# Embedding bags and a residual MLP on one core: weight pieces in quarter DMAs, and one more lent row per sample in one unit of each wide pass

### What does this kernel compute?

```python
pooled = emb_table[x].sum(axis=2)              # 2048 x 26 x 64
feat = pooled.reshape(x.shape[0], -1)          # 2048 x 1664
for w1, b1, w2, b2 in (block 0, block 1, block 2):
    h = relu(feat @ w1 + b1)
    feat = relu(h @ w2 + b2 + feat)
return sigmoid(feat @ lin_w + lin_b)
```

### Which lines change?

Each weight piece is moved by four DMAs (`PARTS`) that split its rows of blocks, spread over the row batches, and the first of the four waits for the slot. A batch is now one band of one unit, with its own register load. In the wide passes unit 0 lends five rows per sample to SP and five to ACT; unit 1 and the narrow passes stay at four. POOL gathers the rest. The lent indices are loaded by ACT with one DMA per pass, unit and field (32) where there were 4.

```diff
-    LENT = (4, 4)
+    LENT = {2: ((5, 5), (4, 4)), 1: ((4, 4),)}
+    PARTS = 4
...
-        def rows_at(engine, f, p, units, q):
-            each = QUARTERS * LENT[f]
-            start = units_before(p, units) * each
+        def rows_at(engine, f, p, units, u, q):
+            start = band_start(p, units, f) + QUARTERS * sum(lent(units, v, f) for v in range(u))
             _, vals = nc.values_load_multi_w_load_instructions(
-                lent_at[f][q:q + 1, bass.ds(start, units * each)], engines=[engine],
+                lent_at[f][q:q + 1, bass.ds(start, QUARTERS * lent(units, u, f))], engines=[engine],
...
-                        for b in range(LENT[f], BAG):
+                        for b in range(lent(units, u, f), BAG):
                             column(shared[:, u, f, :], b, idx, u, col + b).then_inc(pool_landed[u][f], 16)
...
-            for u0, u1, loaded in ((0, WIDE, first_lent_loaded), (WIDE, UNITS, other_lent_loaded)):
-                for f in range(FPC):
-                    act.dma_start(lent_place(f, u0, u1), lent_source(f, u0, u1)).then_inc(loaded, 16)
+            for p, (_, units) in enumerate(ALL_PASSES):
+                for u in range(units):
+                    for f in range(FPC):
+                        act.dma_start(lent_place(p, u, f), lent_source(p, u, f)).then_inc(
+                            other_lent_loaded if p else first_lent_loaded, 16)
...
-                for q in range(BANDS):
-                    at = rows_at(ACT_ENGINE, 1, p, units, q)
-                    for n, (u, j, b) in enumerate(product(range(units), range(QUARTERS), range(LENT[1]))):
+                for q, u in product(range(BANDS), range(units)):
+                    at = rows_at(ACT_ENGINE, 1, p, units, u, q)
+                    for n, (j, b) in enumerate(product(range(QUARTERS), range(lent(units, u, 1)))):
                         act.dma_start(lent_home(u, 1, j, q, b), row_of(at[n])).then_inc(act_landed[u][j], 16)
...
-            def next_piece(p, j, more):
-                if j + WSLOTS < PIECE_COUNT or more:
+            def next_part(p, j, part):
+                if part == 0:
                     piece_used(p, j)
-                    load_piece((j + WSLOTS) % PIECE_COUNT)
+                load_part((j + WSLOTS) % PIECE_COUNT, part)
...
-                for q in range(BANDS):
-                    fetch(p, units, q)
-                    while loaded < min(pieces, pieces * (q + 1) // bands):
+                parts = (WSLOTS if before is None else PIECE_COUNT) * PARTS
+                batches = list(product(range(BANDS), range(units)))
+                for n, (q, u) in enumerate(batches):
+                    fetch(p, units, u, q)
+                    for loaded in range(loaded, min(parts, int(parts * (n + 1) / (over * len(batches))))):
                         if before is None:
-                            load_piece(loaded)
+                            load_part(loaded // PARTS, loaded % PARTS)
                         else:
-                            next_piece(before, loaded, True)
+                            next_part(before, loaded // PARTS, loaded % PARTS)
                         loaded += 1
...
-                stage(p, WIDE, p + 1, WIDE, p - 1, PIECE_COUNT, BANDS * 3 // 4)
+                stage(p, WIDE, p + 1, WIDE, p - 1, 0.75)
```

More of the change, by code:

```diff
@@ L47, in build_rec, with lent, band_start @@
     assert OWN % SLOTS == 0 and ROW_BYTES == 1 << ROW_SHIFT
+    def lent(p_units, u, f):
+        return LENT[p_units][u][f]
+    ALL_PASSES = [(p * WIDE, WIDE) for p in range(WIDE_PASSES)] + [
+        (WIDE_PASSES * WIDE + p, 1) for p in range(NARROW_PASSES)]
+    BAND_OF_PASS = {(units, f): QUARTERS * sum(lent(units, u, f) for u in range(units))
+                    for units in (WIDE, 1) for f in range(FPC)}
+    def band_start(p, units, f):
+        wide, narrow = BAND_OF_PASS[WIDE, f], BAND_OF_PASS[1, f]
+        return p * wide if units == WIDE else p * narrow + WIDE_PASSES * (wide - narrow)
+    BAND_ALL = [band_start(PASSES, 1, f) for f in range(FPC)]
     matrices = [w for pair in zip(w1s, w2s) for w in pair]
@@ L110, in build_rec @@
         idx_b = sb("idx_b", [P, WIDE, (CHUNKS - IDX_HALF) * FPC * BAG], r_x.dtype)
-        lent_idx = [sb(f"lent_idx_{f}", [BANDS, UNITS * QUARTERS * LENT[f]], r_x.dtype) for f in range(FPC)]
-        lent_at = [sb(f"lent_at_{f}", [BANDS, UNITS * QUARTERS * LENT[f]], r_x.dtype) for f in range(FPC)]
+        lent_idx = [sb(f"lent_idx_{f}", [BANDS, BAND_ALL[f]], r_x.dtype) for f in range(FPC)]
+        lent_at = [sb(f"lent_at_{f}", [BANDS, BAND_ALL[f]], r_x.dtype) for f in range(FPC)]
         rows = sb("rows", [P, SLOTS, BAG * DIM])
@@ L185, in row_of, with lent_source, lent_place @@
             return table_bytes[bass.ds(at, ROW_BYTES)].rearrange("(a c) -> a c", a=1)
[L187 to L193, removed]
+        def lent_source(p, u, f):
+            first, units = ALL_PASSES[p]
+            n = first + u
+            return r_x[n * P:(n + 1) * P, FIELDS - FPC + f, 0:lent(units, u, f)].rearrange(
+                "(j q) b -> q j b", q=BANDS)
+        def lent_place(p, u, f):
+            _, units = ALL_PASSES[p]
+            each = lent(units, u, f)
+            start = band_start(p, units, f) + QUARTERS * sum(lent(units, v, f) for v in range(u))
+            return lent_idx[f][:, start:start + QUARTERS * each].rearrange("q (j b) -> q j b", b=each)
+        LENT_LOADS = [sum(units * FPC for _, units in some) for some in (ALL_PASSES[:1], ALL_PASSES[1:])]
         block = ctx.enter_context(nc.Block())
@@ L241, in _, with landed_by @@
             dve.sem_inc(fields_pooled, BASE)
+            def landed_by(p, units, of, u, f):
+                wide, narrow = of(lent(WIDE, u, f)), of(lent(1, 0, f))
+                if units == WIDE:
+                    return (p + 1) * wide
+                return (p + 1) * narrow + WIDE_PASSES * (wide - narrow)
             def pool_fields(p, units, start, end):
@@ L249, in pool_fields @@
                     if g == LAST:
[L250 to L254, removed]
+                        dve.wait_ge(pool_landed[u][f], landed_by(p, units, lambda n: BAG - n, u, f) * 16)
+                        for j in range(QUARTERS):
+                            dve.wait_ge((sp_landed, act_landed)[f][u][j],
+                                        landed_by(p, units, lambda n: n, u, f) * (BANDS * 16))
                         source = shared[:, u, f, :]
@@ L305, in one_pass, with place_rows @@
                     nc.vector.tensor_copy(logits[:, 0:N], first_sum[0:1, 0, 0:N]).then_inc(logits_copied, 1)
-            def place_rows(u0, u1):
+            def place_rows(p0, p1):
                 for f in range(FPC):
-                    each = QUARTERS * LENT[f]
+                    start = band_start(p0, ALL_PASSES[p0][1], f)
+                    end = BAND_ALL[f] if p1 == PASSES else band_start(p1, ALL_PASSES[p1][1], f)
                     nc.vector.tensor_single_scalar(
-                        lent_at[f][:, u0 * each:u1 * each], lent_idx[f][:, u0 * each:u1 * each],
+                        lent_at[f][:, start:end], lent_idx[f][:, start:end],
                         ROW_SHIFT, op=ALU.logical_shift_left).then_inc(lent_at_ready, 1)
[L315 to L318, removed]
+            dve.wait_ge(first_lent_loaded, LENT_LOADS[0] * 16)
+            place_rows(0, 1)
+            dve.wait_ge(other_lent_loaded, LENT_LOADS[1] * 16)
+            place_rows(1, PASSES)
             dve.wait_ge(vecs_turned, 1)
@@ L341, in piece_landed @@
             def piece_landed(p, j):
-                pe.wait_ge(weight_landed[j % WSLOTS], p * (PIECE_COUNT // WSLOTS * 16) + (j // WSLOTS + 1) * 16)
+                pe.wait_ge(weight_landed[j % WSLOTS],
+                           p * (PIECE_COUNT // WSLOTS * PARTS * 16) + (j // WSLOTS + 1) * PARTS * 16)
             def turn(p, units, k):
@@ L498, in load_idx, with load_part @@
                              src.rearrange("(u s) c -> s u c", s=P)).then_inc(done, 16)
-            def load_piece(j):
+            def load_part(j, part):
                 i, r0, r1, c0, c1 = PIECES[j]
-                to = weights[:, j % WSLOTS, 0:(r1 - r0) * (c1 - c0) * P]
-                sp.dma_start(to.rearrange("p (k c) -> p k c", k=r1 - r0),
-                             matrices[i].rearrange("(k p) c -> p k c", p=P)[:, r0:r1, c0 * P:c1 * P]
+                a, z = (r0 + (r1 - r0) * n // PARTS for n in (part, part + 1))
+                width = (c1 - c0) * P
+                to = weights[:, j % WSLOTS, (a - r0) * width:(z - r0) * width]
+                sp.dma_start(to.rearrange("p (k c) -> p k c", k=z - a),
+                             matrices[i].rearrange("(k p) c -> p k c", p=P)[:, a:z, c0 * P:c1 * P]
                              ).then_inc(weight_landed[j % WSLOTS], 16)
@@ L514, in piece_used @@
                     sp.wait_ge(hidden_summed, p * HID + (HID0[i // 2] + c1))
-            def next_piece(p, j, more):
```

(31 more changed lines are left out.)

### What did one profiled run look like?

How to read it: one execution, slowest core, us unless ns; L and a number is a source line. 1 busy time by engine, 2 the same in 40 slices (tenths; PEclk the granted TensorE clock), 3 DMA queues, 4 the chain that set the end, 5 groups by cost and what they waited for, 6 DMA issues and landing times.

```text
span 4145.0 us, 60722 instructions
## 1 busy us (share of the span) xinstructions
PE 1986.3 (48%) x9803; PEld 1695.0 (41%) x9803; DVE 810.9 (20%) x1356; ACT 33.4 (1%) x89; POOL 3020.2 (73%) x3206
## 2 busy tenths in 40 slices
PE   0000199302982049710697008950099401997729
PEld 0000087202861048610585007830088201886629
DVE  0010122201222113221122112220122211232301
ACT  0000000000000000000000000000000000000001
POOL 7777777777777777777777777777777777777740
PEclk9999999656996579855898558975599755998869
DMA  2222144331534324342343423434143431546535
GB/s 65 59 64 60 28 131 108 110 96 30 159 80 124 81 62 142 79 130 60 94 112 101 125 41 96 126 98 125 29 130 92 126 96 28 172 121 223 161 131 182
DMA packets 266992, 422.12 MB, mean 102 GB/s; under 512 B 94323, under 2 KB 124356, under 8 KB 266564
## 3 DMA queue, kind: packets, MB, share of 16 engines
q1 hardware_dynamic: 143456, 310.55, 23.0%
q0 software_dynamic: 102400, 105.06, 11.4%
q10 hardware_dynamic: 20708, 2.24, 2.3%
HBM read 417.57 MB, written 0.01 MB: 101 GB/s over the span
## 4 chain that ended last, share of the span: by engine, by line
POOL 45%; PE 19%; issue 17%; SPq 13%; DMA 4%; DVE 1%; POOLq 0%; ACT 0%; DVEq 0%
POOL rows L206 43%; PE sums L394 12%; SPq L525 10%; PE first_sum L364 7%; DMA rows<-in_emb_table,idx_b 2%; POOL shared L206 2%; SPq L174 2%; DMA weights<-in_w 1%; DVE pooled L260 1%; DMA rows<-in_emb_table,idx_a 0%; PE turned L347 0%; DMA shared<-in_emb_table,idx_b 0%; SPq L503 0%; DMA shared<-in_emb_table 0%; POOLq L229 0%
## 5 line engine op out<-in xcount | busy, mean ns | idle before, releaser
L206 POOL DMA_INDIRECT rows<-in_emb_table,idx_a x1792 | 1691.0, 944 | 549.2 <-issue 546.5
L206 POOL DMA_INDIRECT rows<-in_emb_table,idx_b x1280 | 1207.6, 943 | 390.6 <-issue 384.8
L364 PE MATMUL first_sum<-feat,weights 128*128 128x256 f32 (+1 forms) x1872 | 402.8, 373 | 1820.0 <-DVE feat L272 1756.5
L364 PEld LDWEIGHTS first_sum<-feat,weights 128*128 128x128 f32 x1872 | 336.8, 202 | 1863.5 <-issue 1818.9
L394 PE MATMUL sums<-hidden,weights 128*128 128x256 f32 (+1 forms) x4680 | 960.2, 366 | 159.2 <-DMA weights<-in_w 159.2
L394 PEld LDWEIGHTS sums<-hidden,weights 128*128 128x128 f32 x4680 | 824.8, 195 | 295.3 <-issue 198.9
L260 DVE TENSOR_REDUCE pooled<-rows 128x64 f32<-128x512 f32 x384 | 385.4, 1014 | 1519.9 <-DMA rows<-in_emb_table,idx_b 1240.3
L394 PE MATMUL sums<-feat,weights 128*128 128x256 f32 (+1 forms) x2808 | 563.1, 364 | 42.3 <-DMA weights<-in_w 42.3
L394 PEld LDWEIGHTS sums<-feat,weights 128*128 128x128 f32 x2808 | 497.8, 196 | 105.1 <-issue 45.0
L282 DVE SCALAR_TENSOR_TENSOR sums<-sums,vecs,feat 128x256 f32<-128x256 f32 (+1 forms) x351 | 162.6, 463 | 824.6 <-PE sums L394 817.6
L206 POOL DMA_INDIRECT shared<-in_emb_table,idx_b x128 | 120.8, 944 | 39.0 <-issue 39.0
(11 more groups left out here) (17 smaller groups left out, 20.4 us busy)
## 6 DMA issues: line engine op xcount, KB each, us to landing
shared<-in_emb_table SPq DMA_DIRECT2D x8192, 0.2 KB
shared<-in_emb_table ACTq DMA_DIRECT2D x8192, 0.2 KB
weights<-in_w SPq DMA_DIRECT2D x27, 3584.0 KB
weights<-in_w SPq DMA_DIRECT2D x27, 3072.0 KB
weights<-in_w SPq DMA_DIRECT2D x18, 3328.0 KB
weights<-in_w SPq DMA_DIRECT2D x18, 1664.0 KB
rows<-in_emb_table,idx_a POOLq DMA_INDIRECT x1792
rows<-in_emb_table,idx_b POOLq DMA_INDIRECT x1280
```

What stands on the lines that cost most here:

```text
L206: return pool.indirect_dma_start(out=to[:, at * DIM:(at + 1) * DIM], out_offset=None, in_=table, in_offset=bass.IndirectOffsetOnAxis(ap=id ...
L364: last = nc.tensor.matmul(first_sum[:, m, 0:N], block_of(j, k, m), feat[:, k, 0:N], start=(k == 0 and m % PER_BANK == 0), stop=(k == CHUNK ...
```

### What were the times without the change?

| | us |
|---|---|
| median of 3 runs (lowest, highest) | 4146.59 (4145.53, 4147.56) |
| the profiled execution, time / span | 4146.84 / 4145.0 |
| busy in the span: POOL / PE / DVE / ACT | 3020.2 / 1986.3 / 810.9 / 33.4 |
| chain that ended last: POOL / PE / issue / SP's queue | 45% / 19% / 17% / 13% |
| mean DMA rate | 102 GB/s, 422.12 MB in all |
| granted PE clock over the span | 0.797 of full speed |

### What was expected?

SP was to bound the wide passes at 515 us: passes 1 to 6 lose 90 us, the first narrow pass 18, ACT's index loads 3, the last narrow pass gives back 8; +103 us makes 4250 us, range 4190 to 4300.

### Did it help?

Run time went up by 5.0%.

| | us |
|---|---|
| before, median of 4 runs | 4147.06 (4145.53 to 4147.56) |
| after, median of 4 runs | 4353.2 (4352.43 to 4354.64) |
| ratio, 95% interval | 1.0498 (1.0485 to 1.0512) |

A forecast was written before the change was run, and what follows sets the result against it.

The forecast's parts named there:

- The bound moves from POOL to SP: Wide passes: SP's row fetch, not POOL's gathers, ends the pass, 515 us; passes 1 to 6 lose 15 us each.
- Quarter pieces remove nearly all of the row hold-up: SP's queue, wide pass: 62 us of row issues held up behind weight pieces nearly all go; 1152 rows take 380 us.
- Register loads, weight issues and the slot wait: SP's queue, wide pass: 64 loads 88 us, 48 weight issues 22 us, standing still for a weight slot 20 us.
- Landing and pooling take 3 us after the last issue: End of a wide pass: landing and pooling take SP's 510 us to about 513.
- ACT's additional index loads cost 3 us in pass 0: Start of the kernel: ACT's 28 extra index loads cost 3 us.
- The first narrow pass, +18 us forecast: First narrow pass, where SP already ends last: earlier slot requests and 36 more issues add about 18 us.
- The last narrow pass, -8 us forecast: Last narrow pass: gives back perhaps 8 us.
- The way to a faster kernel that was named, a hidden slot wait or quicker row issues: Wide passes: either lets SP fit under POOL, about 4130 us; chance of faster 0.12.

### Why the prediction had the cause and half of the size

The forecast was 4250 us; the kernel took 4353.2. The main cause of the outcome is that the fifth lent row made SP's row fetch, not POOL's gathers, end wide passes 1 to 6 (and ACT's fetch pass 0). Before, a wide pass took 499.5 us, set by POOL, and SP's fetch took 478 of them. The fifth row gives SP 128 more row DMAs per wide pass, 46 us with their address loads (473.8 us with four rows and the quarter pieces, 519.8 us with five), to save POOL two gathers of 1.25 us. With four lent rows and the quarter pieces the kernel took 4157.55 us; with five, 4353.2. With five on ACT and four on SP it took 4191.55, in a single run. The forecast had this mechanism. What it got wrong is the size of three terms: the row issues still held up behind the quarter pieces, the landing of the last row, and ACT's own fetch in pass 0, which it put at nothing.

**The bound moves from POOL to SP: right.** The chain went from SP 13% to 62%, and VectorE waits 25 us for lent rows at the end of a wide pass, as SP had only 18 us in hand.

**Quarter pieces remove nearly all of the row hold-up: right in kind, too large.** The forecast put the row issues held up behind whole pieces at 62 us per pass and let 2 us of them remain, above a price of 0.33 us a row. Measured against 0.322 us a row the hold-up was 71 us in the last wide pass, and 20 us remained. The 1152 rows came to 391 us where 380 was forecast. This is the largest miss within SP's fetch, 11 us in that pass.

**Register loads, weight issues and the slot wait: right.** The forecast had 88 us for the loads, 22 for the issues and 20 for SP standing still until a weight slot is free. In the last wide pass it was 63 loads at a mean of about 1.39 us, 48 issues at about 0.45 us and a stand of 19.8 us. The stand is on the path, but removing it did not give back its whole length: with every quarter asked for three batches later, SP's fetch was 16 us shorter on average and the pass 9.5 us, as the last row landed 6.5 us later after its issue (4296.33 us in all).

**Landing and pooling take 3 us after the last issue: wrong.** They took 6.3 us in the last wide pass, a landing of 4.3 us and the last two sums, and 5.4 us on average. In the kernel before, SP's last row of that pass landed 1.4 us after its issue; ACT had issued its last one 63 us earlier, against 25 us in the kernel after.

With 11 us of rows less the 2 us allowed for, 3.3 us of landing and pooling, and 1 us before the first row, the last wide pass is 528.3 us where 515 was said. The mean of the six is 528.7: 519.4 of fetch, 5.4 of landing and pooling, and 4.0 from the index load to the first row (4.9 in the four passes that SP enters through the branch of its loop, 2.2 in the other two). That is 175 us over six passes instead of 90, and makes 85 of the 103 us that the forecast lacks.

**ACT's additional index loads cost 3 us in pass 0: wrong, pass 0 lost 20.4 us.** With four lent rows on the same split ACT began just as late (32 index loads, first row at 21.1 us), was done at 463 us, and pass 0 ended at 506.2, 0.4 us later than before: alone, the loads cost almost nothing, as ACT had time to spare. The forecast had left ACT's own fetch out. With five rows it ends pass 0: it grew from 416 to 492.5 us (442 of them with four rows and the split), its start 11 us later is now on the path, and its last row took 11 us to land. From this step come 17 us. How much of it the late start alone would cost was not tested.

**The first narrow pass, +18 us forecast:** 11.3 us. It belongs to the quarter pieces, since with four lent rows and quarters it is 11.5 and with five rows and whole pieces -1.2. **The last narrow pass, -8 us forecast:** -0.7 us.

**The way to a faster kernel that was named, a hidden slot wait or quicker row issues,** did not come: the median time between row issues stayed at 0.32 us, and SP stood still for 19.8 us near the start of the last wide pass.

The two halves of the change were also not two costs that add. With five rows, whole or quarter pieces made no difference (4352.07 and 4353.2 us): 38 us of hold-up per pass were exchanged for 33 us of slot wait and issues, and what remained was given back in pass 0 and the first narrow pass.

### What carries over to other kernels?

Before work is handed from the bounding engine to a helper, price it on the helper: here 46 us of SP's queue were paid for 2.5 us of POOL, with 18 us in hand. The loss is the small difference of two long sums: the forecast missed the length of a wide pass by 2.6% (515 against 528.7 us) and so what a pass loses by half (15 against 29 us); measure the helper's price in the new arrangement before trusting such a difference. Splitting a transfer that is asked for after a wait moves its first part, and the wait with it, ahead; keep the first part where the whole stood. And count a helper's end from the landing of its last transfer while all other queues run, not from its last issue in a quiet stretch.

### What did the runs show of the hardware that was not expected?

A row DMA's way from issue to landing depends on who else fetches rows. With ACT done for 44 us, SP's last row of the last wide pass landed 1.29 us after its issue (five rows, each weight piece whole again); with ACT done for 25 us, 4.28 us (the kernel after); for 6.6 us, 11.53 us (every quarter asked for three batches later). The other wide passes agree: 1.2 to 1.5 us in the kernel before, with ACT done for about 59 us or more, and in each of wide passes 1 to 6 of every kernel the queue that finished first landed its last row 12.1 to 16.5 us after the issue, as the other was still fetching. It is not the number of bytes, since the core moved only 26 to 29 GB/s when these rows were issued, and not POOL alone, whose gathers ran on in every case. The Trainium skill, "DMA: Bandwidth & Descriptors", section "Why a DMA increments its semaphore by 16 and not by 1", says that a DMA from SP or ACT is split over the largest number of engines up to 16 that divides the slowest dimension other than 1 of both its patterns, that a [1, 1] pattern gets one engine, and that the lowest-numbered ones are used. By that rule the rows of SP and ACT would queue at one and the same engine. The trace agrees in part: it records each row DMA as one element of 256 bytes in shape [1, 1], and the kernel before has two semaphore steps for nearly each of them (2303 for 1152 rows on one semaphore). The same section of the Trainium skill says that the issuing sequencer writes the share of the engines that are not used at once, and each used engine adds its own step when its data has landed; two steps fit a DMA on one engine. Which engine it was no run here shows, and that this is the cause of the late landings was not tested.

A DMA issue costs its queue a time that hardly depends on bytes: 0.41 us for a whole piece of up to 3584 KB and 0.40 us (median) for a quarter of one. So four parts cost four issues. The bytes show in the row issues behind it: single ones were held up to 6 us behind whole pieces in the kernel before, and under 1 us behind quarters in the kernel after. The Trainium skill, "DMA: Bandwidth & Descriptors", section "Issuing engines are not separate DMA queues", says that starting a DMA on several engines saves only the time of initiating it, "usually small relative to the DMA itself". For a single row this holds here too, 0.32 us against the 1.2 us or more that it needs to land; but the landings overlap and the issues of one queue do not, so the issues of 1152 rows bound the pass.

A delay crosses engines without showing in the total. In the last wide pass of the kernel after POOL lost 32 us to full row slots (its waits: total, times, longest):

```profile
POOL rows L233 <- issue: 115.7, 379, 0.4
POOL rows L233 <- DVE pooled L293: 31.7, 6, 15.0
```

TensorE waited 53 us for weights in that pass (28 us before), VectorE for TensorE, and POOL for VectorE. POOL's last gather still ended 21 us before SP's last row, so it cost nothing here.
